# Graph attention layer: packed float16 weight pairs as the stationary operand in place of two 0/1 masks

### What does this kernel compute?

```python
def reference(x, adj, W, b_W, a_vec, b_a):        # x (4096, 128) f32, adj (4096, 4096) int32 of 0 and 1
    hn = jnp.maximum(_layernorm(x, axis=-1), 0.0)
    h = hn @ W.T + b_W
    a1, a2 = (a_vec[:128], a_vec[128:])
    e = (h @ a1)[:, None] + (h @ a2)[None, :] + b_a[0]
    e = jnp.where(e > 0, e, 0.2 * e)
    scores = jnp.where(adj > 0, e, jnp.float32(-9e15))
    attention = jax.nn.softmax(scores, axis=1)
    return x + attention @ h
```

### What does the change do?

Up to a factor of the target that the division takes out, exp(leaky(s+t)) is proportional to f(source) x max(G(target), E(source)), with G = exp(-0.8 s) and E = exp(0.8 t) up to constants. The new kernel computes this weight itself. Each G and E is bounded to 1 to 40,000 and packed as two float16 halves (a high part and the rest) in one 32-bit word, of which the high part is the upper half, so that the larger word as a float32 is the pair of the larger value. ScalarE turns the adjacency tile into a mask of 0 or a huge value (Relu with a scale); one VectorE operation, max and then min, gives the packed weights `w`. TensorE reads the high and the low halves of `w` with a step of two float16 as stationary operand: one product of 258 columns for the high half against the high and low halves of `V`, one of 129 for the low half. The sums need no factor of the target any more, so they are read from PSUM with one copy (`take_lows`) and one addition (`join_half`). The bias is added on GpSimd. There are eight mask slots and four weight slots.

```diff
-        v = sb("v", [P, SLOTS, 2 * GC], BF16)
-        cd = sb("cd", [P, 2, SLOTS, 2 * GC], F16)
-        UV = sb("UV", [P, NT, 2, 2 * NF], F16)
+        mask = sb("mask", [P, MASKS, 2 * GC], BF16)
+        w = sb("w", [P, SLOTS, 2 * GC], F32)
+        V = sb("V", [P, NT, 2 * NF], F16)
...
+        w16 = w[:, :, :].rearrange("p a n -> p (a n)").bitcast(F16).rearrange("p (a n h) -> p a n h", a=SLOTS, h=2)
+        pairs16 = pairs[:, :, :].rearrange("p a n -> p (a n)").bitcast(F16).rearrange("p (a n h) -> p a n h", a=2, h=2)
...
-                        sp.wait_ge(v_ready, 2 * (m - HELD) + 2)
+                        sp.wait_ge(mask_ready, m - HELD + 1)
...
-                def c_part(m):
-                    act.wait_ge(v_ready, 2 * m + 2)
-                    if m >= SLOTS:
-                        act.wait_ge(mm_done, m - SLOTS + 1)
-                    nc.scalar.activation(cd[:, 0, m % SLOTS, :], v[:, m % SLOTS, :], ACT.Sigmoid,
-                                         bias=tie_col[:, 0:1], scale=STEEP).then_inc(c_ready, 1)
+                def mask_part(m):
+                    act.wait_ge(adj_loaded[m % HELD], 16 * (m // HELD + 1))
+                    if m >= MASKS:
+
+                        act.wait_ge(w_ready, 2 * (m - MASKS) + 2)
+                    nc.scalar.activation(mask[:, m % MASKS, :], adj_sb[:, m % HELD, :], ACT.Relu,
+                                         scale=CONNECTED).then_inc(mask_ready, 1)
...
-                    for k in range(4 * half, 4 * half + 4):
-                        g = GI * group + k
-                        nc.scalar.activation(fin[:, k, :], ps[:, k, 0:2 * NF], ACT.Copy, scale=ab[:, 0, g:g + 1])
-                        nc.scalar.activation(fd[:, k, :], ps[:, k, 2 * NF:3 * NF], ACT.Copy,
-                                             scale=ab[:, 1, g:g + 1]).then_inc(evacuated, 1)
+                        act.wait_ge(joined, 2 * (group - 1) + half + 1)
+                    k = slice(4 * half, 4 * half + 4)
+                    nc.scalar.activation(fin[:, k, NF:2 * NF], ps[:, k, NF:2 * NF], ACT.Copy).then_inc(taken, 1)
...
+                def weigh(m, side):
+
                     group, at = divmod(m, PAIRS)
...
+                        dve.wait_ge(mask_ready, m + 1)
+                        if m >= SLOTS:
+                            dve.wait_ge(mm_done, m - SLOTS + 1)
+                    nc.vector.scalar_tensor_tensor(w[:, m % SLOTS, side * GC:(side + 1) * GC],
+                                                   g_ps if m < FROM_PS else g_row[:, group * GC:(group + 1) * GC],
+                                                   pairs[:, 1, 2 * at + side:2 * at + side + 1],
+                                                   mask[:, m % MASKS, side * GC:(side + 1) * GC],
+                                                   ALU.max, ALU.min).then_inc(w_ready, 1)
...
-                def d_part(m):
-                    dve.wait_ge(v_ready, 2 * m + 2)
-                    if m >= SLOTS:
-                        dve.wait_ge(mm_done, m - SLOTS + 1)
-                    nc.vector.tensor_scalar(cd[:, 1, m % SLOTS, :], v[:, m % SLOTS, :].bitcast(I16),
-                                            float(NOT_CONNECTED), None, ALU.is_lt).then_inc(d_ready, 1)
...
+                def pack(part):
+
+                    r = slice(*PARTS[part])
+                    dve.wait_ge(exps_ready, part + 1)
+                    nc.vector.tensor_scalar(bounded[:, :, r], eg[:, :, r], CEILING, FLOOR, ALU.min,
+                                            ALU.max).then_inc(bounded_ready, 1)
+                    dve.wait_ge(bounded_ready, part + 1)
+                    nc.vector.tensor_scalar(upper[:, :, r].bitcast(I32), bounded[:, :, r].bitcast(I32), UPPER, None,
+                                            ALU.bitwise_and).then_inc(upper_ready, 1)
+                    dve.wait_ge(upper_ready, part + 1)
+                    nc.vector.tensor_copy(pairs16[:, :, r, 1], upper[:, :, r])
+                    nc.vector.tensor_tensor(pairs16[:, :, r, 0], bounded[:, :, r], upper[:, :, r],
+                                            ALU.subtract).then_inc(pairs_ready, 1)
...
                         for k in range(k0, k1):
                             col = side * GC + k * P
-                            c, d = cd[:, 0, m % SLOTS, col:col + P], cd[:, 1, m % SLOTS, col:col + P]
-                            nc.tensor.matmul(ps[:, k, 0:2 * NF], c, UV[:, jt, 0, :], start=(jt == 0),
-                                             stop=False, skip_group_check=True)
-                            for part in range(2):
-                                last = nc.tensor.matmul(ps[:, k, 2 * NF:3 * NF], d, UV[:, jt, 1, part * NF:(part + 1) * NF],
-                                                        start=False, stop=(jt == NT - 1), skip_group_check=True)
+                            nc.tensor.matmul(ps[:, k, 0:2 * NF], w16[:, m % SLOTS, col:col + P, 1], V[:, jt, :],
+                                             start=(jt == 0), stop=False, skip_group_check=True)
+
+
+                            last = nc.tensor.matmul(ps[:, k, 0:NF], w16[:, m % SLOTS, col:col + P, 0], V[:, jt, 0:NF],
+                                                    start=False, stop=(jt == NT - 1), skip_group_check=True)
```

More of the change, by code:

```diff
@@ L11 @@
 I32 = mybir.dt.int32
-I16 = mybir.dt.int16
 BF16 = mybir.dt.bfloat16
@@ L23 @@
 SPREAD_MAX = 8.0
[L27 to L33, removed]
+SLOPE_OUT = 1.0 - SLOPE
+CEILING = 40000.0
+FLOOR = 1.0
+UPPER = 0xFFFFE000 - (1 << 32)
+CONNECTED = 2.0 ** 120
 _SETS = ((0, 4), (4, 8), (8, 16), (16, 24), (24, 32))
@@ L60, in gat_layer_kernel @@
     SLOTS = 4
-    EARLY = 2
+    MASKS = 8
     FROM_PS = 2
     STEPS = 7
-    ADD_AT = (4, 7)
-    SCALE_AT = (5, 8)
-    ROWS_AT = (7, 10)
+    TAKE_AT = (2, 3)
+    JOIN_AT = (1, 2)
+    INVERT_AT = (5, 7)
+    SCALE_AT = (9, 11)
+    ROWS_AT = (9, 11)
+    REST_AT = HELD + MASKS + 2
     SETS = _SETS
@@ L109, in gat_layer_kernel @@
         cc = sb("cc", [P, 2], F32)
[L110 to L113, removed]
+        norm = sb("norm", [P, 1], F32)
+        root = sb("root", [P, 1], F32)
         gg = sb("gg", [P, 2], F32)
         st = sb("st", [P, NT, 2], F32)
[L116 to L121, removed]
+        eg = sb("eg", [P, 2, NT], F32)
+        bounded = sb("bounded", [P, 2, NT], F32)
+        upper = sb("upper", [P, 2, NT], F32)
+        pairs = sb("pairs", [P, 2, NT], F32)
+        ev = sb("ev", [P, NT], F32)
+        evr = sb("evr", [P, NT], F32)
         tt = sb("tt", [P, 10], F32)
@@ L174, in gat_layer_kernel @@
         scores_ready = sem("scores_ready")
-        p_ready = sem("p_ready")
-        q_ready = sem("q_ready")
+        exps_ready = sem("exps_ready")
+        bounded_ready = sem("bounded_ready")
+        upper_ready = sem("upper_ready")
+        pairs_ready = sem("pairs_ready")
         rows_spread = sem("rows_spread")
[L178 to L181, removed]
+        g_row_ready = sem("g_row_ready")
+        gT_ready = sem("gT_ready")
+        g_kept = sem("g_kept")
+        g_rest_loaded = sem("g_rest_loaded")
         t_limits = sem("t_limits")
@@ L286, in _ @@
                     load_adj(m)
-                    if m == HELD + 2:
-                        sp.wait_ge(qT_ready, 1)
+                    if m == REST_AT:
+                        sp.wait_ge(gT_ready, 1)
                         for b in range(4):
[L291 to L299, removed]
+                            sp.dma_start(g_dram.rearrange("(g b p) -> b g p", b=4, p=32)[b, :, :],
+                                         gT[32 * b:32 * b + 32, :]).then_inc(g_kept, 16)
+                    if m == REST_AT + 3:
+                        sp.wait_ge(g_kept, 4 * 16)
+                        sp.dma_start(g_row[:, GC:N], g_dram[GC:N].rearrange("(a n) -> a n", a=1).to_broadcast([P, N - GC])
+                                     ).then_inc(g_rest_loaded, 16)
                     if group >= 1 and at == PAIRS - 2:
@@ L342, in weights, with products @@
                         act.wait_ge(shift_ready, 1)
-                    nc.scalar.activation(ew[:, 0, r], st[:, r, T], ACT.Exp, bias=tt[:, 4:5])
-                    nc.scalar.activation(ew[:, 1, r], st[:, r, T], ACT.Exp, bias=tt[:, 5:6],
+                    nc.scalar.activation(eg[:, 0, r], st[:, r, S], ACT.Exp, bias=tt[:, 6:7], scale=-SLOPE_OUT)
+                    nc.scalar.activation(eg[:, 1, r], st[:, r, T], ACT.Exp, bias=tt[:, 4:5],
+                                         scale=SLOPE_OUT).then_inc(exps_ready, 1)
+                    nc.scalar.activation(ev[:, r], st[:, r, T], ACT.Exp, bias=tt[:, 5:6],
                                          scale=SLOPE).then_inc(weights_ready, 1)
-                def products(c, u):
+                def products(c):
                     if c < GI // CT:
@@ L382, in scale_rows, with take_lows @@
                     ins.then_inc(scaled_rows, 1)
-                def evacuate(group, half):
+                def take_lows(group, half):
```

(122 more changed lines are left out.)

180 lines of the change are left out of this document (55 added, 125 removed).

### What does the profiler show before the change?

One profiled execution on the slowest core, in us unless ns is written; L12 is line 12 of the kernel. 1 busy time (PEld: TensorE's weight loads), 2 busy tenths in 40 slices (PEclk: granted clock), 3 DMA queues, 4 the chain that ended last, 5 costly groups with the idle time before them and its releaser, 6 DMA issues.

```text
span 268.5 us, 7485 instructions
## 1 busy us (share of the span) xinstructions
PE 255.5 (95%) x3176; PEld 235.4 (88%) x3176; DVE 245.2 (91%) x361; ACT 189.5 (71%) x246; POOL 20.2 (8%) x43
## 2 busy tenths in 40 slices
PE   2999899999999999999999999999999999999992
PEld 2677788999998899999999999999999999999992
DVE  5998999999999999999999999998897999996176
ACT  2779999999968956767737987655529986555231
POOL 1187200000000106000000000000000000000000
PEclk9999999999999999999999999999999999999999
DMA  6999787998889979899998797999995879950002
GB/s 213 402 416 413 269 254 291 355 378 316 291 296 338 314 260 332 248 323 387 384 352 304 269 323 258 319 388 375 305 298 181 272 259 319 320 170 0 2 7 73
DMA packets 24193, 75.67 MB, mean 282 GB/s; under 512 B 1632, under 2 KB 5984, under 8 KB 24032
## 3 DMA queue, kind: packets, MB, share of 16 engines
q1 hardware_dynamic: 24016, 75.06, 79.3%
q10 hardware_dynamic: 144, 0.13, 0.2%
HBM read 73.08 MB, written 2.11 MB: 280 GB/s over the span
## 4 chain that ended last, share of the span: by engine, by line
issue 67%; DVE 12%; PE 10%; ACT 6%; POOL 2%; DMA 1%; POOLq 0%; ACTq 0%; DVEq 0%
DVE v L472 7%; PE ps L813 3%; PE ps L810 3%; ACT fin L359 3%; PE ps L788 2%; ACT cd L373 1%; DMA wp<-in_w_pack 1%; PE ps L798 1%; DVE UV L605 1%; DVE stats L562 1%; POOL tt L772 1%; ACT UV L365 1%; PE ps L851 1%; DVE cd L482 1%; ACT L373 0%
## 5 line engine op out<-in xcount | busy, mean ns | idle before, releaser
L810 PE MATMUL ps<-UV,cd 128*128 128x258 f16 x1024 | 235.1, 272 | 2.9 <-ACT cd L373 2.4
L813 PE MATMUL ps<-UV,cd 128*128 128x129 f16 x2048 | 235.1, 222 | 0.0
L813 PEld LDWEIGHTS ps<-UV,cd 128*128 128x128 f16 x2048 | 199.7, 98 | 13.4
L373 ACT ACTIVATE cd<-v,tie_col 128x2048 f16<-128x2048 bf16 x62 | 123.8, 2021 | 45.4 <-PE ps L813 27.5
L472 DVE SCALAR_TENSOR_TENSOR v<-adj_sb,pcol,q_row 128x1024 bf16<-128x1024 int32 x124 | 153.7, 1277 | 0.0
L810 PEld LDWEIGHTS ps<-UV,cd 128*128 128x128 f16 x1024 | 100.7, 98 | 4.2 <-ACT cd L373 3.3
L482 DVE TENSOR_SCALAR cd<-v 128x2048 f16<-128x2048 int16 x64 | 44.0, 687 | 7.5 <-PE ps L813 6.9
L359 ACT ACTIVATE fin<-H,ewr 128x129 f32<-128x129 f32 x64 | 20.2, 390 | 0.2 <-DVE ewr L594 0.2
L393 ACT ACTIVATE fin<-ps,ab 128x258 f32<-128x258 f32 x24 | 12.4, 518 | 10.5 <-PE ps L813 10.5
L779 POOL PARTITION_ALL_REDUCE bad<-bad x1 | 0.4, 382 | 159.7 <-DVE bad L545 159.7
L798 PEld LDWEIGHTS ps<-wp,hT 128*128 128x128 f32 x64 | 8.3, 193 | 4.0 <-ACT hT L312 2.3
(11 more groups left out here) (100 smaller groups left out, 86.1 us busy)
## 6 DMA issues: line engine op xcount, KB each, us to landing
adj_sb<-in_adj_t SPq DMA_DIRECT2D x64, 1024.0 KB, 5.9
xT<-in_x_t SPq DMA_DIRECT2D x8, 256.0 KB, 6.7
out<-xT SPq DMA_DIRECT2D x7, 256.0 KB, 6.3
x_sb<-in_x_p SPq DMA_DIRECT2D x3, 512.0 KB, 7.0
q_row<-q_dram SPq DMA_DIRECT2D x1, 1536.0 KB, 9.9
x_sb<-in_x_p SPq DMA_DIRECT2D x2, 256.0 KB, 4.0
wp<-in_w_pack ACTq DMA_DIRECT2D x1, 131.0 KB, 3.8
out<-xT SPq DMA_DIRECT2D x1, 128.0 KB, 1.8
```

What stands on the lines that cost most here:

```text
L373: nc.scalar.activation(cd[:, 0, m % SLOTS, :], v[:, m % SLOTS, :], ACT.Sigmoid, bias=tie_col[:, 0:1], scale=STEEP).then_inc(c_ready, 1)
L810: nc.tensor.matmul(ps[:, k, 0:2 * NF], c, UV[:, jt, 0, :], start=(jt == 0), stop=False, skip_group_check=True)
L813: last = nc.tensor.matmul(ps[:, k, 2 * NF:3 * NF], d, UV[:, jt, 1, part * NF:(part + 1) * NF], start=False, stop=(jt == NT - 1), skip_grou ...
```

### What were the times without the change?

| | before |
|---|---|
| measured time, median of 3 | 269.94 us (269.91 to 270.37) |
| profiled execution: time, span | 270.03 us, 268.5 us |
| PE busy | 255.5 us (95%) |
| PEld busy | 235.4 us (88%) |
| DVE busy | 245.2 us (91%) |
| ACT busy | 189.5 us (71%) |
| POOL busy | 20.2 us (8%) |
| DMA | 75.67 MB, mean 282 GB/s |

### Faster or slower?

Faster: a run takes 17.2% less time than it did.

| | before | after |
|---|---|---|
| measured time, median | 269.93 us | 223.41 us (223.02 to 224.01) |
| ratio to before | | 0.828 (95% interval 0.8267 to 0.8292) |
| span of the profiled execution | 268.5 us | 221.4 us |
| PE / DVE / ACT busy | 95 / 91 / 71% | 89 / 85 / 72% |

A forecast was written before the change was run, and what follows sets the result against it. TensorE, VectorE and loads were to reach nearly one pace after ScalarE held the first group: 73 us, plus 134, 3 and 5, gives 215 us of span; with 1.5 us above it, 217 us, range 208 to 238.

The forecast's parts named there:

- the dropped product: TensorE, per pair of tiles: one 129-column product and its load fewer, 0.171 us for a pair, 60 us less in all.
- VectorE's 44 us for the second mask: VectorE: it loses the second mask's 44 us but keeps 128 max-min operations, 160 us, plus about 16 us of row work.
- Not all of it can arrive: Whole kernel: TensorE at 2.74 us per double tile, VectorE and the loads come to nearly the same pace.
- Weights at a stride of four bytes: TensorE weight loads: if strided loads cost 193 ns unhidden, the kernel takes about 425 us; any slower result got chance 0.05.
- first weights near 20 us: Kernel start: first weights near 20 us, one or two later than the differences before, for the packing chain.
- first 16 double tiles done near 73 us: First target group: its 16 double tiles end near 73 us, held by ScalarE.
- ScalarE leading at 3.1 us for a double tile: First target group: ScalarE makes masks between the group's first products, about 3.1 us per double tile, and leads.
- the packing chain: Kernel start: packing before the first weights, put at one or two us later than the differences before.
- 48 double tiles and hand-overs: After the first 16 double tiles: 48 more at 2.8 us make 134 us, group ends with hand-over about 3.
- the tail: Kernel end: the time behind the last product, put at 5 us.

### Why was the prediction right, and where its sum was off?

**The main cause.** TensorE's products set the time before, and the dropped one gave the gain, which the rest of the change let through. A pair of tiles (128 sources, 128 targets) took 0.2291 us with products of 258, 129 and 129 columns and takes 0.1667 us with 258 and 129; over 1,024 pairs that is 64 us less (the prediction had put it at 60), of which 46.5 us (269.93 to 223.41 us) reach the end. With a second product of 129 columns put back into the new kernel and nothing else changed, it took 272.6 us. That a large part would not arrive, because the other engines and the loads stand close behind, was predicted and came.

**Both halves of the change were needed.** The prediction took the gain from the dropped product and counted VectorE's 44 us for the second mask only as what makes room for it. Four times show how the two depend on each other: before 269.7 us; before with one product left out 257.6 us (one run; VectorE full, 244.3 of 256.0 us busy); new kernel with three products 272.6 us (one run; VectorE waits 41.7 us for TensorE); new kernel 223.4 us. The dropped product is worth 12 us with two masks and 49 us with the single max-min. The rest of the change is worth 34 us with two products, and costs 3 us with three. That rest is more than the second mask: it also has one copy of the sums in place of two scaled ones, more mask slots and the bias on GpSimd, and no run tells their shares apart.

**"Not all of it can arrive" held.** The prediction put TensorE at 2.74 us for a double tile, the loads at 2.5 to 2.7 us and VectorE at 2.5 us with 16 us of other work. Measured: 16 x 0.1667 = 2.67 us, adjacency tiles every 2.56 us (1.05 MB at 409 GB/s), and VectorE 2.39 us for two max-min operations (4.79 us for four in a row), with 0.6 us of other work behind every fourth in the first group. With the 129-column product left out altogether the new kernel still took 221.95 us, 1.5 us less, though part of what it saved went to a lower granted clock (0.91 on average). So there is next to nothing to gain from fewer products now; with half of the adjacency bytes left out it took 217.4 us.

**Weights at a stride of four bytes** were the way named to a slower kernel, at about 425 us. It did not happen: the strided float16 loads take 98 ns, as the packed ones did, beside 206 ns for the float32 loads of the same trace, and hide behind 129 columns. The price named for it was too high as well: it counted the duration of a load as the distance to the next, while in the kernel before 3,072 loads of 98 ns, 301 us in sum, overlapped within 235 us of products. The Trainium skill, TensorE: Matmul & The Clock Gate, section "Weight-path perf modes — Fast Weight Load (FWL) and DoubleRow", gives packed or strided as the read pattern of the fast load, and says that it is on for 128 weights of a type other than FP32. By that rule strided float16 weights can still be loaded fast, and the trace agrees.

**The sum was 6 us low (217 against 223.4), all of it in the first target group.** The terms were: first weights near 20 us, first 16 double tiles done near 73 us, ScalarE leading at 3.1 us for a double tile. Measured: first weights at 25.2 us, products of the group done near 81 us, 8 us later.
- The late start: ScalarE's first exponentials stood behind its first mask, which waited for an adjacency tile until 18.4 us, and the packing waited for them until 20.7 us. With the two exchanged, the first weights came at 20.8 us and the kernel took 220.15 us, so this order cost 3.3 us. Part of that is TensorE's clock: with the late start it fell to 1.2 GHz for 3.4 us from 38.3 us on, behind a pause of 2.4 us, at a cost of about 1.6 us; with the two exchanged it did not. The prediction had put the packing chain at one or two microseconds behind the differences of the kernel before, which started at 16.8 us, not at 18 or 19.
- ScalarE held the group only at its start. Between 25.2 and 42.5 us VectorE waited 6.7 us for masks, rows and high parts from it, and so its third double tile started at 38.3 us, 11 us later than in the kernel before. From there on ScalarE did not lead: it needed 5.44 us for two double tiles (two masks, four scaled rows, a high part), that is 2.72 and not 3.1, and between 42.5 and 76.7 us VectorE never waited for a mask. VectorE led, at 2.70 us (two max-min pairs and one low part in 5.39 us).
- The sum went on from the 73 us as if the products of the group had ended there, with nothing between its last weights and its last product. The last weights were done at 76.7 us, and one and a half double tiles of products, 4 us, still followed.

The even pace of VectorE and ScalarE in that group, from their timelines (start us, duration us, instruction):

```profile
42.52 4.87 DVE L468 SCALAR_TENSOR_TENSOR w<-g_row,pairs,mask 128x1024 f32<-128x1024 f32 x4
47.31 0.69 DVE L581 TENSOR_TENSOR V<-fin,V 128x516 f16<-128x516 f32 x1
47.91 4.87 DVE L468 SCALAR_TENSOR_TENSOR w<-g_row,pairs,mask 128x1024 f32<-128x1024 f32 x4
...
45.42 3.69 ACT L378 ACTIVATE mask<-adj_sb 128x2048 bf16<-128x2048 int32 x2
49.02 1.27 ACT L364 ACTIVATE fin<-H,evr 128x129 f32<-128x129 f32 x4
50.32 0.64 ACT L370 ACTIVATE V<-fin 128x516 f16<-128x516 f32 x1
50.86 3.69 ACT L378 ACTIVATE mask<-adj_sb 128x2048 bf16<-128x2048 int32 x2
```

**The rest of the sum came out, in part by luck.** 48 double tiles and hand-overs were put at 137 us, and the products took from 80.8 to 216.9 us, 136 us; the tail was put at 5 and was 4.6 us. Within that the hand-overs were about 3 us dearer than "about 3" (TensorE paused 3.7, 1.5 and 1.1 us there, 6.3 us in all; with half of the adjacency bytes only 1.3 us were left) and the products cheaper, 2.67 in place of 2.8 us for a double tile, 6 us over 48: two misses that offset each other.

### What carries over to other kernels?

When the leading engine loses a quarter of its work, price each of the others as if it were the leader, and look for operations in an engine's order that stand behind a wait they don't need: here an exponential behind a mask that waited for a load cost 3.3 us, and the copies out of PSUM stand behind such masks at the group changes, where TensorE paused 6.3 us (moving the copies was not tried). Two reliefs that are each worth little (12 us, and minus 3 us) can be worth 46 us together, so undo them singly before crediting one. Where the queue of loads is already full, moving one to an earlier place may only move the wait: with a 1.5 MB load moved six double tiles forward the pause that it caused fell from 3.7 to 1.3 us, masks waited for their tiles from 64 us on in place of 72, and the time stayed (223.2 against 223.4 us).

### What did the runs show of the hardware?

- Product spacing follows the columns closely: 0.1667 us for 258 and 129 columns at the granted clock of 1.00, with both weight loads hidden. The Trainium skill, TensorE: Matmul & The Clock Gate, section "Back-to-back issue gap", has N/2.4 + 2.5 ns for an isolated product at the high clock. An estimate from that page is 110.0 + 56.3 = 166.3 ns, and the trace agrees. For a stream of products with their weight loads the same section puts 128 columns at about 81 ns; here the third product of 129 columns, with its own load, added 0.0624 us (0.2291 against 0.1667), and the measurement decides.
- The adjacency stream of the kernel after ran at 406 to 418 GB/s in 17 of the 23 slices from 72 to 199 us, beside TensorE, VectorE and ScalarE at work, which is a double tile every 2.56 us; over the whole stretch, with its breaks, the DMA engines moved 394 GB/s. The Trainium skill, DMA: Bandwidth & Descriptors, section "Where 436 GB/s comes from", puts the ceiling of the ports at 435 GB/s. This trace of one core stays a little below it. The same section says that between HBM and SBUF the memory side binds, at about 358 GB/s; here, with one core at work, it did not, and the measurement decides.
- A TensorE with more pauses ran part of its products at the lower level of its clock. With the 129-column product left out, it was busy 24.0 of 30 us between 120 and 150 us, with a pause of 3.5 us up to 126.4 us, at a granted clock of 0.85, where the kernel after had 1.00. So in that run part of the saved columns was paid back as slower ones, in its tail too (0.87 from 190 to 218 us). The busy share alone doesn't tell: from 60 to 75 us of the same run TensorE was busy 10.2 of 15 us at a granted clock of 1.00.
- A store that waits for its rows holds up the loads that SyncE issues behind it. In the kernel after the two stores of a group took their place at 105.8 us, and the next adjacency load was issued at 111.6 us; a mask then started 5.0 us after the one ahead of it, in place of 2.56. What that costs in time was not run by itself.

```profile
105.76 5.77 SPq L288 DMA_DIRECT2D out<-xT  x2
111.57 11.59 SPq L265 DMA_DIRECT2D adj_sb<-in_adj_t  x6
```

```profile
111.89 1.91 ACT L378 ACTIVATE mask<-adj_sb 128x2048 bf16<-128x2048 int32 x1 [0.56 <-DMA adj_sb<-in_adj_t]
116.91 1.91 ACT L378 ACTIVATE mask<-adj_sb 128x2048 bf16<-128x2048 int32 x1 [3.10 <-DMA adj_sb<-in_adj_t]
```
